# Another order for the tail of attention in a fused embedding, attention and feed-forward kernel

**Trace summary.** The page is one execution under the profiler, slowest core; times in us unless marked ns, Lnnn a source line. Parts: engine busy times, 40 slices in busy tenths (PEclk is TensorE's granted clock), DMA queues, the critical chain, the costliest instruction groups (busy, mean ns, idle before and its releaser), DMA issues.

```text
span 75.7 us, 1670 instructions; the slowest of 8 cores (73.7 to 75.7 us)
## 1 busy us (share of the span) xinstructions
PE 65.6 (87%) x596; PEld 44.0 (58%) x596; DVE 50.9 (67%) x133; ACT 32.9 (43%) x78; POOL 32.4 (43%) x88
## 2 busy tenths in 40 slices
PE   5915999995968999999899999899999999999910
PEld 2305659982347947975455475453586476777900
DVE  3803539999773175884886989965685976955750
ACT  0702269712211145335975576469200176864300
POOL 5888032648612000330358676877400800754400
PEclk9998579999999999999999999999999999999998
DMA  0949922994399931001111100000000000000014
GB/s 0 192 97 318 275 65 45 307 322 164 39 159 172 196 72 34 23 23 34 36 34 38 33 23 9 0 0 0 9 0 0 0 0 0 0 9 0 0 38 142
DMA packets 3966, 5.51 MB, mean 73 GB/s; under 512 B 1117, under 2 KB 2806, under 8 KB 3958
## 3 DMA queue, kind: packets, MB, share of 16 engines
q1 hardware_dynamic: 3262, 3.78, 17.2%
q0 software_dynamic: 320, 1.20, 9.0%
q10 hardware_dynamic: 376, 0.43, 2.7%
HBM read 5.73 MB, written 0.34 MB: 80 GB/s over the span
## 4 chain that ended last, share of the span: by engine, by line
PE 66%; DVE 14%; ACT 6%; issue 6%; POOL 3%; DVEq 0%
PE banks L1140 8%; PE banks L822 7%; PE banks L905 6%; PE banks L1017 6%; PE banks L1159 5%; ACT probs L483 4%; PE banks L912 4%; DVE rden L555 4%; PE banks L1006 4%; PE banks L972 4%; PE banks L1035 3%; POOL rs_x L327 3%; PE banks L982 2%; PE banks L834 2%; PE banks L1027 2%
## 5 line engine op out<-in xcount | busy, mean ns | idle before, releaser
L689 DVE TENSOR_REDUCE mx<-banks 111x2 f32<-111x222 f32 (+2 forms) x24 | 13.8, 612 | 3.9 <-PE banks L982 3.8
L483 ACT ACTIVATE probs<-banks 128x666 f32<-128x666 f32 (+2 forms) x24 | 10.9, 509 | 3.7 <-PE banks L1006 3.6
L375 POOL TENSOR_SCALAR_AFFINE_SELECT probs<-probs 128x256 f32<-128x256 f32 (+1 forms) x24 | 8.9, 391 | 5.4 <-ACT probs L483 5.2
L822 PE MATMUL banks<-const-bfloat16-1.0 128*128 128x512 bf16 x26 | 8.0, 442 | 0.8 <-PEq L1233 0.8
L382 POOL TENSOR_TENSOR hTl<-hh,hTh 128x333 f16<-128x333 f32 x5 | 4.0, 803 | 6.6 <-ACT hTh L506 6.4
L359 POOL TENSOR_SCALAR mhl<-mx 111x6 f16<-111x6 f32 x8 | 2.1, 258 | 9.9 <-DVE mx L689 9.9
L905 PE MATMUL banks<-xlnT,wqkv_sb 128*128 128x128 f32 (+1 forms) x48 | 6.3, 281 | 0.0
L905 PEld LDWEIGHTS banks<-xlnT,wqkv_sb 128*128 128x128 f32 x48 | 5.7, 192 | 0.7 <-ACT xlnT L439 0.5
L1017 PE MATMUL banks<-probs,V 128*32 128x333 f32 (+2 forms) x96 | 5.8, 345 | 0.0
L1140 PE MATMUL banks<-xfl,wgu_sb 128*128 128x333 f16 x20 | 5.8, 306 | 0.0
L1140 PE MATMUL banks<-xfh,wgu_sb 128*128 128x333 f16 x20 | 5.8, 306 | 0.0
(11 more groups left out here) (142 smaller groups left out, 141.5 us busy)
## 6 DMA issues: line engine op xcount, KB each, us to landing
wqkv_sb<-in_wqkv_t SPq DMA_DIRECT2D x1, 768.0 KB, 5.8
wgu_sb<-in_wgu POOLq DMA_DIRECT2D x1, 768.0 KB, 8.5
sel_sb<-in_select SPq DMA_DIRECT2D x1, 512.0 KB, 6.6
rows_sb<-in_rows SPq DMA_DIRECT2D x1, 384.0 KB, 6.1
wd_sb<-in_wd POOLq DMA_DIRECT2D x1, 384.0 KB, 7.9
xs<-in_x_mix SPq DMA_DIRECT2D x2, 128.0 KB, 3.6
wb_sb<-in_wbt ACTq DMA_DIRECT2D x1, 256.0 KB, 5.7
xf<-in_x_flat SPq DMA_DIRECT2D x1, 256.0 KB, 6.5
```

What stands on the lines that cost most here:

```text
L375: g.affine_select(out=blk, in_=blk, compare_op=ALU.is_ge, fill=0.0, base=0, pattern=[[0, 2], [1, rows]], channel_multiplier=-1).then_inc(s ...
L483: a.activation(probs[0:rows, pr, :, QOFF[kt]:QOFF[kt] + QW[kt]], pair[0:rows, :].rearrange("p (e w) -> p e w", e=2)[:, :, off:off + QW[kt] ...
L689: last = v.tensor_reduce(mx[0:QT, pr, t, :], both[:, :, off:off + QT * (t + 1)], axis=AX.X, op=ALU.max)
L822: mm(dst, ones[:, 0:P], ones, start=True, stop=True)
```

**Timings so far.**

| what | us |
|---|---|
| median of 3 runs (lowest, highest) | 77.98 (76.18, 78.25) |
| the profiled execution, its own time | 77.46 |
| its span, slowest core (core 6) | 75.7 |
| spans of the eight cores | 73.7 to 75.7 |
| TensorE matmuls busy | 65.6 (87% of the span) |
| VectorE busy | 50.9 (67%) |
| ScalarE busy | 32.9 (43%) |
| GpSimd busy | 32.4 (43%) |
| filler F in step 6 (2 matmuls), from 45.87 | 0.54 |
| waits of TensorE for ScalarE, 44 to 64 us | 0.50 and 0.17 |

**Reference program.**

```python
h = h + _L0_attn_ref(_layernorm(h), wq, wk, wv, wo)   # 16 heads of 16
h = h + _L0_ffn_ref(_layernorm(h), w_gate, w_up, w_down)

# attention, per head
scores = jnp.where(causal, q @ k.T * scale, -jnp.inf)
out = jax.nn.softmax(scores) @ v
# then the output projection: out @ wo.T
```

**Change tried.** The second residual tile moves into the second half of bank 2, beside the first, so its matmul no longer clears the bank and the sums of tile 0 wait for all three projections. The values of group 1 start in step 6 in place of the filler, and the scores of pair 6 go between those values. The residuals of tiles 0 and 1 go between the last scores instead of behind the last values. The scores by key of pairs 6 and 7 take bank pair 0, then 2. The values of the last group use bank 0 instead of bank 4. On VectorE the transpose of group 1 (`turn(1)`) goes behind the last `shift_queries`.

```diff
-FIRST = {1: [("W", 0, 0), ("W", 0, 1), ("W", 1, 0), ("W", 1, 1)], 6: [("F", 2, 0)], 7: [("V", 1, 0)]}
+FIRST = {1: [("W", 0, 0), ("W", 0, 1), ("W", 1, 0), ("W", 1, 1)]}
 BETWEEN = {1: [("Q", 3, 0)], 2: [("Q", 5, 0)],
-           3: [("W", 2, 0)], 5: [("V", 0, 1), ("V", 0, 2)], 7: [("V", 1, 1), ("V", 1, 2)]}
-AFTER = {1: [("K", 3, 0)], 2: [("K", 5, 0)], 3: [("W", 2, 1)], 4: [("V", 0, 0)]}
+           3: [("W", 2, 0)], 5: [("V", 0, 1), ("V", 0, 2)], 7: [("V", 1, 1), ("T", 6, 0), ("V", 1, 2)]}
+AFTER = {1: [("K", 3, 0)], 2: [("K", 5, 0)], 3: [("W", 2, 1)], 4: [("V", 0, 0)], 6: [("V", 1, 0)]}
...
-UNITS += [("T", 6, 0), ("X", 7, 0), ("T", 6, 1), ("V", 2, 0), ("T", 7, 0), ("V", 2, 1), ("T", 7, 1), ("V", 2, 2),
-          ("R", 0, 1), ("V", 3, 0), ("V", 3, 1), ("V", 3, 2), ("R", 0, 0)]
+UNITS += [("X", 7, 0), ("T", 6, 1), ("R", 0, 0), ("T", 7, 0), ("V", 2, 0), ("T", 7, 1), ("R", 1, 0), ("V", 2, 1),
+          ("V", 2, 2), ("V", 3, 0), ("R", 2, 0), ("V", 3, 1), ("V", 3, 2)]
 UNITS += [("O", 0, 1), ("O", 0, 0), ("O", 2, 1), ("O", 2, 0)]
...
-    return (2, 0)[(pr + f + (pr == HPAIRS - 1)) % 2]
+    return (0, 2)[f] if pr >= HPAIRS - 2 else (2, 0)[(pr + f) % 2]
...
-        RES = (bank[2][:, 0:MODEL], bank[5][:, 0:MODEL], bank[6][:, 0:MODEL])
+        RES = (bank[2][:, 0:MODEL], bank[2][:, MODEL:2 * MODEL], bank[6][:, 0:MODEL])
...
-        WV = (bank[7], bank[7], bank[3], bank[4])
+        WV = (bank[7], bank[7], bank[3], bank[0])
...
-                    elif u == ("M", 7, 1):
-                        turn(1)
                 elif u == ("X", HPAIRS - 1, 0):
                     shift_queries(pr)
+                    turn(1)
...
-            ffn_sums(0, 2)
+            ffn_sums(0, 3)
...
-            for b, n in zip((7, 6, 3), WARM):
+            for b, n in zip((7, 0, 3), WARM):
...
-            def residual_tokens(f):
-
-                for t in ((0, 1), (2,))[f]:
-                    rows = TILES[t][1]
-                    mm(RES[t][0:rows, :], ident[0:rows, 0:rows], resid[0:rows, t, :], start=True, stop=False,
-                       skip_group_check=True)
+            def residual_tokens(t):
+
+                rows = TILES[t][1]
+                mm(RES[t][0:rows, :], ident[0:rows, 0:rows], resid[0:rows, t, :], start=(t != 1), stop=False,
+                   skip_group_check=True)
...
                 elif kind == "R":
-                    if f == 0:
+                    if pr < 2:
 
                         pe.wait_ge(s["row_max"], 2 * HPAIRS)
-                        pe.wait_ge(s["exp_done"], 3 * HPAIRS - 2)
                     else:
 
                         pe.wait_ge(s["shifted"], HPAIRS)
-                    residual_tokens(f)
+                    residual_tokens(pr)
```

More of the change, by code:

```diff
@@ L1090, in _ @@
                     weighted_values(u)
-                elif kind == "F":
-                    keep_warm(bank[6], pr)
                 elif kind == "R":
-                    if f == 0:
+                    if pr < 2:
                         pe.wait_ge(s["row_max"], 2 * HPAIRS)
-                        pe.wait_ge(s["exp_done"], 3 * HPAIRS - 2)
                     else:
                         pe.wait_ge(s["shifted"], HPAIRS)
-                    residual_tokens(f)
+                    residual_tokens(pr)
                 elif kind == "O":
```

**Estimate beforehand.** The prediction took TensorE and VectorE to share the bound, VectorE setting when scores may overwrite a bank pair. Its terms were summed as about 0.3 us slower, giving 78.2 us, with a range of 76.4 to 79.2.

**Effect.** The edit cost 1.7% of the run time.

The changed kernel took 77.82 us (median of 4 runs, 77.47 to 77.89); the kernel before, run beside it, 77.35 us (4 runs, 76.18 to 78.25). The ratio is 1.017, with a 95% interval of 1.009 to 1.025: slower, by some 0.7 to 1.9 us, and whether by more than 2% is open. The ratio compares only executions in the faster of the two states that this program shows, all four of the changed kernel and two of the kernel before (76.18 and 76.72), so it is larger than the ratio of the two medians, 1.006.

The account below looks back on a forecast made before the run.

Parts of the forecast that it names:

- the removed filler is no gain: Step 6: filler ends at 46.41, but the next scores need row maxima that VectorE delivers at 46.45; no gain by itself.
- the transposes of pair 7's maxima can start only 0.13 us earlier: Last transposes of the maxima: held by GpSimd's split, over at 50.32, they start about 50.40, not 50.53; 0.13 us won.
- the same work, only reordered: TensorE from the last transposes of maxima to the first output projection: work unchanged; last values end at 55.65, not 54.72.
- the projections' end would be lost by 0.1 us: Output projections: VectorE needs 1.89 us, first half covers 1.30; last two start about 57.6, end 58.45, not 58.37.
- sharing a bank makes the feed-forward start 0.3 to 0.5 us later: Tile 0's sums wait for the last projection, about 58.5, with epsilon and applications queued behind: feed-forward 0.3 to 0.5 us later.
- The terms as I wrote them: Whole kernel: 0.1 us lost at the projections and 0.3 to 0.5 at the feed-forward, summed as about 0.3 us slower.
- The faster outcome: Earlier pair 6, removed filler and TensorE waits (0.54, 0.50, 0.17) all come off: 77.0 us; chance 0.06 for over 2% faster.

**Why the prediction was right in direction and short in size.**

The changed kernel is slower by 1.7% (0.9 to 2.5), and the main cause is that work of VectorE which had been hidden behind TensorE's own work no longer is: the chain behind the last values, and the sums behind the last projections. I go by a stretch on TensorE, from the start of the transposes of pair 4's maxima to the first gate matmul over all 333 rows. It took 18.67 us before and 19.53 changed, as the median of the eight cores, with the same length on all but one core of the changed kernel and two of the kernel before. The 0.86 us is made up of three parts:

- **The new order from the transposes of pair 7's maxima on, above all the residuals ahead of the last values: 0.61 us.** With this order put back and a separate bank for tile 1's residual the stretch was 18.58 us; add the shared bank's 0.34 and it is 18.92, against 19.53 as changed. (The two parts add up: with the residuals late, the shared bank again makes 19.18 - 18.84 = 0.34.) Of the 0.61, 0.46 lies at the projections. The second half of them needs what VectorE makes of the last values. It could start only at 57.00, when VectorE's first transpose back had ended, 1.69 us behind the start of the first projection at 55.31. Before, TensorE had residuals and the first six projections to do behind the last values; changed, it had only the six projections, 1.36 us by their starts, and waited for 1.69 - 1.36 = 0.33. The other 0.12 are two longer steps: the first two projections behind values, or behind a wait, start 0.28 us apart and not 0.216. With the residual of one tile alone put back behind the last values all of the 0.46 was gone, and the stretch fell by 0.50, from 19.53 to 19.03. The other 0.15 lies ahead of the projections, where TensorE takes 5.30 us and had taken 5.15. The starts of single matmuls say where: the residuals of tiles 0 and 1 hold TensorE for 1.26 us in two pieces, where they took 0.97 in one, and the values, in fewer pieces, for 2.50 us and not 2.64.
- **The shared bank: 0.34 us.** The sums of tile 0 wait until tile 1's projection has ended, and tile 2's epsilon, behind them in VectorE's queue, waits too; the feed-forward's transposes start 1.91 us after the projections, not 1.57. With a separate bank 0.34 came back (19.53 to 19.19), and the kernel before with the shared bank alone lost 0.34 (18.67 to 19.01). The matmuls of ones in this place do not hide it: they end 0.38 us ahead of the transposes that they should lead up to.
- **The rest of the change: 0.09 us won.** Values of group 1 in step 6 without filler, pair 6's scores earlier, bank pairs in turn and the last values in bank 0, all together: 18.58 against 18.67. Which of them wins it was not separated.

Point by point:

- I said that the removed filler is no gain, since the scores behind it wait for row maxima. Right: in its place TensorE waited 0.35 us for VectorE, and these scores start 2.66 us behind the transposes of pair 4's maxima in both kernels.
- I said that the transposes of pair 7's maxima can start only 0.13 us earlier, held by GpSimd's split of the maxima. Right: 0.10. In both kernels the split ends 6.48 us behind the transposes of pair 4's maxima; the transposes of pair 7's start 0.15 us behind that before, and 0.06 changed.
- I said that from there to the first projection TensorE has the same work, only reordered, and put the cost of reordering at nothing. Wrong by 0.15 us.
- I said that the projections' end would be lost by 0.1 us, the new wait less the 0.13 won. This term failed in size: the net loss up to that end was 0.51 (-0.10 + 0.15 + 0.46). VectorE's chain was taken at its right length, about 1.9 us, but I let only the last two tiles' projections of the second half (0.86 us) wait for it, to 57.6, where TensorE could have had them at 55.65 + 1.30 + 0.43 = 57.38, a wait of about 0.2. But the projection of tile 2, whose 0.43 us I counted as done, stands ahead of them in the queue and itself waits for the first of the two transposes back. All three came late, by 0.33 us, and the two longer first steps of 0.06 were in no term.
- I said that sharing a bank makes the feed-forward start 0.3 to 0.5 us later. Right: 0.34, added alone, taken out alone, and taken out with the residuals late.
- The terms as I wrote them come to 0.4 to 0.6; I called their sum about 0.3. Measured in the stretch it was 0.86.
- I forecast 78.2 us, and 77.82 was measured. That these lie so near each other is luck in part: I started from 77.98, the median of three executions. When the kernel before was timed again beside the experiments, 44 times in all, its medians were 76.93 and 76.91; 0.3 us on top of that would have been 77.2, 0.6 under the measured time. Whether the change stays within 2%, to which I gave a chance of 0.86, the ratio's interval leaves open; the 1.1% of the stretch speaks for it.
- The faster outcome, in which the earlier scores let the waits and the filler all come off, did not come: with the two costly parts back the remainder was worth 0.09 us.

The point on the shared bank has a page beside it. The Trainium skill, in PSUM — Partial Sum Buffer, section "PSUM bank collisions raise a hardware error", says to guard the PSUM by bank and group of 32 partitions, not by address. By that rule VectorE may not read one residual tile while TensorE writes the other, though they lie in different columns, and the longer wait is the price. No run here lets them collide, so the traces show only that price, 0.34 us.

What stays open: the ratio of 1.017 stands for 1.3 us, the stretch for 0.86. The difference lies inside the interval, and the loading stages, which vary by up to 2.1 us between cores, can hold it. The ratio rests on two executions of the kernel before, 76.18 and 76.72; against the 76.9 of the later timings the changed kernel's 77.82 is 0.9 us more, near the stretch, but the two were not timed side by side. The ratios of the four experiments that stayed slower than before agree with it: they stand for 0.33 to 0.63 us, where the stretch was longer by 0.34 to 0.52.

**What to carry to other kernels.**

Work that stands in an engine's queue between a producer and a consumer that must wait for another engine can be what hides that wait. Before moving it, write down how long the other engine's chain keeps the consumers (here 1.7 us from the first projection on) and what is left to cover it (here 1.4), and reckon from the first consumer in the queue that waits, not from the last. One of the two moved pieces put back was enough to end the wait. A bank that is shared by two tiles joins their waits; the cost is paid not only by the tile that waits but by what is queued behind it, so it is worth looking for another bank that has come free (one was there).

**What the runs showed that I had not expected.**

The stages are far steadier than the kernel's time: in the six experiments the stretch of 18 to 19 us agrees within 0.04 us over the eight cores, while the times of one kernel spread by over 1 us. Costs of 0.1 us, about a seventh of a per cent of the kernel, can be told apart by such a stretch in one profile, where the timings of the whole kernel gave intervals 0.5 to 1.9% wide.

The residual of one tile of 128 rows took 0.63 us on the chain when scores stood ahead of it and scores or values behind it, and two tiles together took 1.06 us, 0.53 each: alone it costs about 0.1 us more than its share of the pair. Single starts show the same: the two matmuls of such a residual start 0.32 us apart where the group begins, and 0.216 within it, and scores or values start 0.31 us behind its last matmul, where a projection starts 0.216 behind it. What in TensorE makes these steps longer was not isolated.
